# Expert stages: the order of router scores and the first two tiles' gate and up products

## The diff under test

TensorE issues tile 0's gate and up products after the first four scores, then the first batch's transposes, then tile 1's gate and up, then the other 28 scores without a break. ScalarE's second activation for the scores (`squash(1, REST)`) and its first copy of the weights' rows, and VectorE's second `judge`, move into the tile loop. In m1 and m2 the picking, marking, weighing and turning of later batches come one tile later.

```diff
-    PICK, MARK, WEIGH, TURN = (0, 0, 1, 3) if NT == 5 else (0, 1, 2, 4)
+    JUDGE, PICK, MARK, WEIGH, TURN = (0, 0, 0, 1, 3) if NT == 5 else (1, 1, 2, 3, 5)
...
                 mm = scores(n)
             mm.then_inc(logits_ready, 1)
-            for n in range(TT, 5 * TT):
-                scores(n)
+            enter(0, 0)
             turn(0)
-            for n in range(5 * TT, NTOK):
+            enter(0, 1)
+            for n in range(TT, NTOK):
                 mm = scores(n)
             mm.then_inc(logits_ready, 1)
             for b in range(NB):
                 for f in range(NT):
-                    enter(b, f)
+                    if b * NT + f >= 2:
+                        enter(b, f)
...
             squash(0, FIRST)
-            keep_rows(0)
-            squash(1, REST)
...
                     act.activation(silu[:, g % 3, :], PS[:, (b * NT + f) % 2, :], ACT.Silu).then_inc(silu_ready.sem, 1)
+                    if g == 0:
+                        keep_rows(0)
+                    if g == 1:
+                        squash(1, REST)
...
             weigh(0)
-            judge(1, REST)
-            if kind == "top_softmax":
-                dve.wait_ge(exp_out, 2)
...
                     if f == KEEP and b >= 1:
                         add_x(b - 1)
+                    if g == JUDGE:
+                        judge(1, REST)
+                    if kind == "top_softmax" and g == WEIGH:
+                        dve.wait_ge(exp_out, 2)
```

## The program it belongs to

```
scores = router(x)                          # E = 8, 8 or 32 experts
m0: top 2 of logits, softmax of those;  m1: softmax, then top 2;  m2: sigmoid, top 4 of score + bias, normalised
y = sum over picked experts e of  weight_e * down_e( silu(x @ gate_e) * (x @ up_e) )
m0 and m1 add a shared expert for all tokens
```

## Baseline

| | |
|---|---|
| time, median of 3 | 4503.06 us (4500.5 to 4503.2) |
| profiled execution, own time | 4501.69 us |
| its span | 4499.8 us |
| PE busy | 3850.7 us (86%) |
| DVE busy | 3105.2 us (69%) |
| ACT busy | 2739.0 us (61%) |
| POOL busy | 1609.5 us (36%) |
| mean granted TensorE clock | 0.947 |

### Profiler output for the unedited kernel

How to read it: one execution, slowest core, us unless ns; L and a number is a source line. 1 busy time by engine, 2 the same in 40 slices (tenths; PEclk the granted TensorE clock), 3 DMA queues, 4 the chain that set the end, 5 groups by cost and what they waited for, 6 DMA issues and landing times. The chain is left out here.

```text
span 4499.8 us, 70056 instructions
## 1 busy us (share of the span) xinstructions
PE 3850.7 (86%) x24474; PEld 1542.7 (34%) x24474; DVE 3105.2 (69%) x4838; ACT 2739.0 (61%) x4401; POOL 1609.5 (36%) x1140
## 2 busy tenths in 40 slices
PE   5677878776999999997999988888888789999997
PEld 0122222224434434443444432222221244444443
DVE  6899999995666655554655668877887266666664
ACT  7999999994345553225222237666777466666664
POOL 7999999993223310000100012111110033333331
PEclk9999999997989998998999989999998699999999
DMA  1221333333133203322333211111100132222221
GB/s 68 38 46 39 58 60 60 60 58 62 65 69 57 50 15 118 100 69 78 113 103 103 96 40 32 31 29 27 27 24 1 59 76 69 69 71 67 71 71 38
DMA packets 225119, 268.86 MB, mean 60 GB/s; under 512 B 94952, under 2 KB 134248, under 8 KB 223984
## 3 DMA queue, kind: packets, MB, share of 16 engines
q1 hardware_dynamic: 224752, 264.11, 24.2%
HBM read 164.63 MB, written 36.45 MB: 45 GB/s over the span
## 5 line engine op out<-in xcount | busy, mean ns | idle before, releaser
L1772 POOL TENSOR_TENSOR a_dmg<-a_d_pad 128x1856 f32<-128x1856 f32 (+3 forms) x256 | 1002.6, 3968 | 36.9 <-PE PS L1879 21.7
L1452 ACT ACTIVATE a_probs<-PS 128x512 f32<-128x512 f32 x1024 | 538.2, 605 | 277.4 <-PE PS L1290 277.2
L1501 DVE TENSOR_REDUCE a_mx<-PS 128x2 f32<-128x1024 f32 x512 | 603.0, 1220 | 110.2 <-PE PS L1277 101.9
L2081 DVE SCALAR_TENSOR_TENSOR a_bond<-a_a_pad,a_pos,PS 128x512 f32<-128x512 f32 (+3 forms) x1024 | 665.8, 717 | 0.3 <-PE PS L1879 0.3
L593 ACT ACTIVATE m_silu<-PS 128x512 f32<-128x512 f32 x344 | 205.3, 597 | 630.7 <-PE PS L521 627.5
L1961 ACT ACTIVATE a_dmg<-a_dmg,w_a 128x1856 f32<-128x1856 f32 (+3 forms) x256 | 489.8, 1913 | 3.7 <-POOL a_dmg L1772 3.7
L1953 ACT ACTIVATE a_bond<-a_bond 128x1856 f32<-128x1856 f32 (+3 forms) x256 | 466.9, 1824 | 26.7 <-DVE a_bond L2081 25.5
L686 DVE TENSOR_TENSOR m_prod<-m_silu,PS 128x512 f32<-128x512 f32 x344 | 236.3, 687 | 298.1 <-PE PS L525 284.3
L1879 PE MATMUL PS<-a_dmg,w_a 128*32 128x480 f32 (+3 forms) x2048 | 277.6, 615 | 134.1 <-ACT a_dmg L1961 133.5
L1879 PE MATMUL PS<-a_bond,w_a 128*32 128x480 f32 (+3 forms) x2048 | 283.4, 627 | 126.0 <-ACT a_bond L1953 113.0
L521 PE MATMUL PS<-X,w_m 128*128 128x512 f32 x688 | 355.2, 598 | 1.4 <-ACT m_silu L593 1.4
(11 more groups left out here) (308 smaller groups left out, 6346.4 us busy)
## 6 DMA issues: line engine op xcount, KB each, us to landing
f_swap<-f_crossed SPq DMA_DIRECT2D x512, 64.0 KB, 2.0
m_spread<-scratch SPq DMA_DIRECT2D x152, 192.0 KB, 2.7
m_spread<-scratch SPq DMA_DIRECT2D x208, 128.0 KB, 2.9
scratch<-a_probs SPq DMA_DIRECT2D x64, 256.0 KB, 10.5
f_v_even<-f_v SPq DMA_DIRECT2D x128, 128.0 KB, 2.3
strip_scratch<-a_parts SPq DMA_DIRECT2D x96, 128.0 KB, 2.3
m_spread<-scratch SPq DMA_DIRECT2D x48, 256.0 KB, 3.3
m_spread<-scratch SPq DMA_DIRECT2D x144, 64.0 KB, 2.7
```

Of the source, the lines that this page charges most:

```text
L1452: act.activation(probs[:, step % RING, j, :], PS[:, 4 + v % 3, :], ACT.Exp)\
L1501: dve.tensor_reduce(mx[:, g % 2, tt, 2 * pr:2 * pr + 2], PS[:, bank:bank + 2, :], AX, ALU.max, negate=True).then_inc(maxed.sem, 1)
L1772: return pool.tensor_tensor(dmg[:, n % RING, :, t0:], later, own, ALU.subtract)
L2081: m = dve.scalar_tensor_tensor(bond[:, n % RING, c, t0:], a_pad[:, g, d + t0:d + T], pos[:, d:d + 1], PS[:, OWN + g, t0:], ALU.add, ALU.su ...
```

## Forecast, written ahead of the run

The prediction took TensorE to bound each expert stage's start and the tile loop behind it, with only its clock able to change. Two clock cases, added by weight, took about 7 us off, giving 4496 us, between 4484 and 4504.

## Measured

Run time stayed within half a per cent, down by 0.27%.

| | before | after |
|---|---|---|
| median | 4499.33 us (4482.98 to 4514.2, 18 runs) | 4488.17 us (4475.84 to 4498.28, 18 runs) |
| profiled execution's span | 4499.8 us | 4490.6 us |
| PE busy | 3850.7 us | 3849.0 us |
| ACT busy | 2739.0 us | 2748.2 us |
| mean granted clock | 0.947 | 0.948 |

The ratio is 0.9973, with a 95% interval of 0.9962 to 0.9984: 12 us less, between 7 and 17.

The account below looks back on a forecast made before the run.

Parts of the forecast that it names:

- TensorE bounds the stage's start and the order alone saves nothing there: Start of each expert stage and tile loop behind: TensorE always busy, all products still done, so moving them saves nothing itself.
- TensorE's clock: Expert stages' start: what can change is the clock, at half through all scores; about 7 us off over both clock cases.
- the half-clock time that remains: Each expert stage: about 17 us at half clock goes to about 14, or to 5.5 if the scores hold the clock.
- likelier case: Moved scores lose the clock midway, next tiles pay a second rise: 1.5 us saved a stage, 4.5 us in three.
- The other case: Moved scores hold the clock: half-clock time about 5.5 us, some 5.8 us saved a stage, 17 in all; chance three in ten.
- The table loads and the judging inside the loop: Tile loop: two extra 1.28 us loads and second judging may cost about 1 us a stage; as much start idle goes.
- The strongest way to the other side: Stage start: split wide products never raise the clock before scores, loads and judging stall tiles: about 3 us a stage, 4512 us.

Follow-up runs that it names:

- the last comparison: TensorE's old order put back in the changed kernel, the rest of the change kept, compared once more with the kernel before: 4486.56 us (12 runs), ratio 0.9979.

## Afterwards

### Why the prediction held, and where its terms were off

The prediction took 7 us off the 4503 us of the kernel before and came to 4496. Measured were 4488.2 us against 4499.3, which is 12 us off (7 to 17), or 0.27%. So 3.7 us of the 8 us between forecast and result come from the starting value, and the rest from a gain larger than forecast. A change within 0.2% had been called likelier (0.58) than the larger one that was measured (0.36).

**That TensorE bounds the stage's start and the order alone saves nothing there: right for the stages.** TensorE was busy without a gap from the first score to the second batch in the kernel before, and all products are still there. (It was not busy in the whole of every stretch that was read, as the prediction had it: from 1141 to 1144 us it was for 2.13 of 3.00 us, as the first score begins at 1141.87.) What the change moved on the other engines gave next to nothing in the stages: with TensorE's old order put back and the rest of the change kept, the three stages took 955.00 and 956.49 us in two traces, against 956.25 before and 948.92 and 948.34 with the whole change.

**The main cause of the gain, as far as one is shown, is TensorE's clock, as predicted: it accounts for the 7.3 and 7.9 us that the three expert stages gained in two traces.** In the change, wide products (512 columns) stand behind the first four scores and bring the granted clock from 0.50 to 1.00 before most of the scores are issued. Half-clock time in the three stages fell from 53.2 to 37.6 us. Half of the difference is 7.8 us, and the stages became 7.3 us shorter. Eight unused wide passes a stage, put into the kernel before at the same places, brought the same clock: 56 score passes in 7.59 us, against about 12 us at half clock; 24 added passes cost 4.1 us in the stages where 21.6 us at half clock would have been due, and the kernel's time stayed at 1.0008 (0.9993 to 1.0022) of before. The stages' gain is some 60% of the 12 us; what made the rest is not shown.

**The step that was mis-sized is the half-clock time that remains.** As its likelier case the prediction had 17 us going to about 14, worth 1.5 us a stage, because the scores would lose the clock halfway. They did lose it, but in m0 later: at 1153.1 us, 4.6 us after their run began, with 43 of 56 passes issued (the other 13 took the 3 us behind, at half clock); and the clock had risen at 1146.3, not 1147.5. m0 came to 10.2 us at half clock and 3.4 us saved, more than twice the term. In m1 and m2 13.7 us remained, close to the 14, but m1 had begun with 19.0. m1 saved 1.5 us and m2 2.4 us, so the sum of this case, 4.5 us, should have been 7.8. The other case, in which the scores hold the clock to the end and 17 us are saved, did not occur in any of the six stages of the two traces. Weighted 0.7 to 0.3, the two cases make 8.3 us, where the prediction wrote about 7. That this lies near the measured 7.3 is in part luck.

**The table loads and the judging inside the loop were put at a cost of 1 us a stage, against as much idle time that would go from the stage's start: neither term was there, and they cancelled.** The two added table loads a stage fell into time in which ScalarE waited. In the kernel before TensorE had no gap at the stages' starts that could go. What TensorE did lose was something the prediction left out: 0.74 us in m1 and 0.55 us in m2 waiting for the first batch's weights, since the transposes now follow the first tile directly. Against that stands a stall of 1.36 us in m2's loop that went with the later picking and turning, also not foreseen; it is gone with TensorE's old order too, and is still there with the unused products alone.

**The strongest way to the other side**, to 4512 us, was that wide products split by the transposes never raise the clock before the scores. It did not happen to the change, but something close to it was seen. With the moved scores in two runs of 14 and only one tile ahead of the first, the clock in m2 stayed at 0.50 until the scores were through, for 23.9 us, and that stage took 522.42 us against 520.42 before. The whole kernel took 0.9981 of before, where 0.9955 had been expected of a clock that is held.

**What is open.** The comparison says 12 us (7 to 17), and a second one 0.9974 (0.9956 to 0.9991); the stages account for 7.3 and 7.9. The remaining 4 us or so are within the intervals. But the kernel with TensorE's old order and the rest of the change also measured 0.9986 (0.9968 to 1.0003) and 0.9979 (0.9959 to 0.9999) with stages no more than 1.3 us shorter; over its 22 runs that is 7.3 us (2.7 to 11.8). With the scores in two runs of 14 the kernel measured 0.9981 (0.9970 to 0.9993) with stages no shorter at all. All kernels that hold the change's part on ScalarE and VectorE lie 4 to 10 us below what their stages account for, in six comparisons; the one without it, the kernel before with unused products, lies 0.5 us below. These comparisons share their runs of the kernel before and have one trace each, so this is a pattern and no proof. So either this part gains some microseconds of clock in other stages, or chance does it; the measured times alone do not tell the change from the kernel with TensorE's old order (each against its own runs of the kernel before, the change is 3.6 us faster, with an interval from 9.5 faster to 2.3 slower). The stretch behind the last expert stage, the same code in all, took from 1849.0 to 1868.1 us over eight traces, with 190 to 246 us of it at half clock; a gain of 5 us there cannot be seen in single traces.

The Trainium skill, page "TensorE: Matmul & The Clock Gate", section "What's actually happening", says that the throttled clock is the default, that activity releases it, and that the point of the switch varies from run to run, as it is not tied to the kernel's start. The traces agree on the variation: the changed kernel had 10.2 us at half clock in m0 in one trace and 11.5 in another. Busy time alone did not release the clock here: with TensorE's old order put back it was busy for all of the 14 us from 1146 to 1160 us, the first 11 with score passes and transposes, at a granted clock of 0.50.

The Trainium skill, page "ScalarE: Activation LUTs", section "What ACT_TABLE_LOAD costs", gives 1283 ns for the load and about 1380 ns more for a drain with every switch of set. The load agrees (1.28 us). The drain does not show here: in the changed kernel's timeline of ScalarE at the start of m0 the load begins 0.02 us behind the exponential's end, and the silu 0.02 us behind the load's.

```profile
1144.03 0.23 ACT L583 ACTIVATE m_score<-m_score 128x32 f32<-128x32 f32 x1 [3.12 <-DVE m_score L653]
1144.28 1.28 ACT L592 ACT_TABLE_LOAD   x1
1145.58 0.60 ACT L592 ACTIVATE m_silu<-PS 128x512 f32<-128x512 f32 x1
```

### What to carry to other kernels

Where an engine is busy without a gap and the stage is still slow, look at the granted clock of that stretch; work that doesn't raise it, here small score products, is best put behind work that does, and the order is judged by half-clock time in the windows. How much of such work is needed is less sure: two tiles with only the transposes between them raised it ahead of the scores in nine of nine stage starts (in seven before the second tile began), one tile ahead of a run of scores failed to in two of six. A gain of some microseconds in a kernel whose other stages swing by nearly 20 us is measured by the stage's own length in the trace, and over many runs; where the two disagree, as for the kernel with TensorE's old order (7 us by its runs, 1.3 at most by its stages), the difference has to be told.

### What the runs showed of the hardware that was not expected

- Over the 23 runs of the kernel before in the last comparison, from 4477 to 4512 us, time follows the mean granted clock (correlation -0.95, about 3 us for each 0.001). Where in the kernel the clock differs from run to run, one number for each run doesn't tell; over the eight traces the stretch behind m2 had 190 to 246 us at half clock.
- TensorE at full clock in the score passes: 56 passes took 7.74 us with about 4.6 us of them at 1.00; with the moved scores in three runs and a tile between them 18 passes took 2.07 us at 1.00, 0.115 us each, against 0.214 us at 0.50. A pass of 8 columns costs 0.54 of its half-clock time at full clock, one of 512 columns half (1.02 and 2.05 us a pair).
